# A two-layer attention kernel with routed experts: table products in one pass, division on transposed blocks, and a scatter that adds into the result

### What does this kernel compute?

```python
# layer 0: window attention with relative positions, then an MLP
attn = einsum('bqc,bkc->bqk', q * scale, k)
rel_h = einsum('bhwc,hkc->bhwk', r_q, Rh)      # per query row: a table of that row
rel_w = einsum('bhwc,wkc->bhwk', r_q, Rw)      # per query column: a table of that column
attn = softmax(attn + rel_h + rel_w)
x = shortcut + (attn @ v) @ proj_w + proj_b
x = x + gelu(layer_norm(x) @ fc1_w + fc1_b) @ fc2_w + fc2_b
# layer 1: causal attention, then a mixture of 8 experts, 2 of which take each token
t = t + attention(layer_norm(t))
combine = ...                                  # the two gates of a token, else 0
out = sum(combine[:, e:e+1] * (gelu(xn @ w1[e] + b1[e]) @ w2[e] + b2[e]) for e in range(8))
return t + out
```

### What was edited?

- **Table products.** `s_q` and `rel_w` become float32r. Each slot of `s_q` now holds q's high part, its low part and its high part again, against the table's high part, high part and low part, so that one product of one record stands for the float32 product. SP moves q with six transfers in place of two: four of the high part, and two of the low part, which DVE makes (`low_queries_a`). The table is loaded at the start in 16 pieces and split by ACT (`tables_set`) and DVE (`low_tables`); POOL fills the rest of `s_q` (`query_rows_set`).
- **Division.** `normalise_a` works as `normalise_b` does; POOL then puts the result in image order in `o_a` (`place_a`). PE may go on to the next group once the first transpose is done (`dn_a`, `dn_b`).
- **Counts.** The matmuls that count tokens per expert take bf16 operands.
- **Result.** The residual is stored to the result as soon as it is known (`store_t2`); each tile's scatter adds its rows there. `y_dram`, its loads and the closing additions are gone. Rows past the end point outside the result and are dropped.
- **Order.** All `step` and `last` lists are rewritten.

```diff
-            rel_w = sb("rel_w", [P, 2 * WS, P])
+            rel_w = sb("rel_w", [P, 2 * WS, P], F32R)
-            s_q = sb("s_q", [P, PAIRS, TOK])
+            s_q = sb("s_q", [P, PAIRS, TOK], F32R)
...
-        rel_loads = ((s_q[:, :, :], a["slot_rows_q"].unsqueeze(1).to_broadcast([P, PAIRS, TOK])),
-                     (rel_w[:, :, :], a["rel_tables"]))
+        rel_loads = [(q_rows_in, a["slot_rows_q"])]
+        for s in (0, SLOT):
+            for part, tables in zip(raw_tables, TABLES):
+                rel_loads += [(part[s + HD * n:s + HD * (n + 1)], a["rel_tables"][r:r + HD, tables])
+                              for n, r in enumerate((s, s, s, s + SLOT - HD))]
...
-                for e in range(2):
-                    sp.dma_start(s_q[SLOT * e:SLOT * e + HD, :, :], staged_a[:, e, :]).then_inc(q_in_a, 16)
+                for s in (0, SLOT):
+                    for r in (s, s + 2 * HD):
+                        sp.dma_start(s_q[r:r + HD, :, :].bitcast(F32), staged_a[:, s // SLOT, :]).then_inc(q_in_a, 16)
+                sp.wait_ge(ql_a, i + 1)
+                for s in (0, SLOT):
+                    sp.dma_start(s_q[s + HD:s + 2 * HD, :, :].bitcast(F32), low_q[:, s // SLOT, :]).then_inc(q_in_a, 16)
...
-                sp.dma_start(t2_dram[2 * i:2 * i + 2].rearrange("t p d -> p t d"), by_tile(x_4[:, :])).then_inc(t2_out, 16)
+                sp.dma_start(out[2 * i:2 * i + 2].rearrange("t p d -> p t d"), by_tile(x_4[:, :])).then_inc(t2_out, 16)
...
             def tile_out(t):
                 gp.wait_ge(y_sb, t + 1)
+                if t == 0:
+                    gp.wait_ge(t2_out, 16 * (B - 1))
+                if t == EARLY:
+                    gp.wait_ge(t2_out, 16 * B)
                 if t:
                     gp.wait_ge(y_sent[(t - 1) % 2], 16 * ((t - 1) // 2 + 1))
                 gp.indirect_dma_start(
-                    out=y_dram, out_offset=bass.IndirectOffsetOnAxis(
+                    out=out.rearrange("t p d -> (t p) d"), out_offset=bass.IndirectOffsetOnAxis(
                         ap=tile_x[t % RING][:, DEST:DEST + 1].bitcast(U32), axis=0),
-                    in_=y_out[t % 2][:, :], in_offset=None).then_inc(y_sent[t % 2], 16)
+                    in_=y_out[t % 2][:, :], in_offset=None, bounds_check=TOKENS - 1, oob_is_err=False,
+                    compute_op=ALU.add).then_inc(y_sent[t % 2], 16)
...
+            def low_queries_a(i):
+                dv.wait_ge(qh_a, i + 1)
+                if i:
+                    dv.wait_ge(q_even, i)
+                    dv.wait_ge(q_done, i)
+                dv.tensor_tensor(flat(low_q).bitcast(F32R), BANK_A[0:DC, 1], flat(staged_a[:, 0:2, :]),
+                                 ALU.subtract).then_inc(ql_a, 1)
...
-                    dv.stream_shuffle(den[:, :], src, [HD] * 32).then_inc(dn_a, 1)
+                    dv.transpose(turned, BANK_Z[:, 0:TOK]).then_inc(dn_a, 1)
                     dv.wait_ge(dn_a, done)
-                    dv.reciprocal(den[:, :], den[:, :]).then_inc(rc_a, 1)
+                    dv.reciprocal(sums, blocks[:, :, HD]).then_inc(rc_a, 1)
...
-            dv.wait_ge(t2_in, 16)
-            for q in range(4):
-                dv.wait_ge(y_in[q], 32)
-                now = slice(NT // 4 * q, NT // 4 * (q + 1))
-                after(dv.tensor_tensor(t2_all[:, now, :], t2_all[:, now, :], y_all[:, 0, now, :], ALU.add))
-                dv.tensor_tensor(t2_all[:, now, :], t2_all[:, now, :], y_all[:, 1, now, :], ALU.add).then_inc(mixed, 1)
```

More of the change, by code:

```diff
@@ L706, in step @@
                 for i in d:
+                    scatter(1)(i)
                     scatter(2)(i)
@@ L958, in step @@
                     queries_b(i)
+                    keys_b(i)
+                for i in d:
+                    gap_exps(i)
                 for i in a:
@@ L997, in step @@
                     exp_b(3)(i)
+                for i in b:
+                    channels_m(i)
+                for i in c:
                     exp_b(4)(i)
@@ L1381, in route_constants @@
                     dv.wait_ge(route_in, ROUTE_IN)
+                    after(dv.tensor_copy(before16[:, :], before[:, :]))
                     after(dv.tensor_reduce(lane[:, :], before[:, :], AX.X, ALU.add))
@@ L1515, in step @@
                 for i in b:
+                    reduce_a(1)(i)
+                for i in d:
+                    choose(i)
+                for i in b:
                     reduce_a(2)(i)
+                    route_constants(i)
                 for i in c:
@@ L1539, in step @@
                     reduce_b(2)(i)
+                for i in a:
+                    low_queries_a(i)
+                    low_keys_a(i)
+                for i in c:
                     reduce_b(3)(i)
@@ L1557, in step @@
                     spread_m(i)
-                    norm_m(i)
                 for i in a:
                     rel_columns(0)(i)
+                for i in d:
+                    tables(i)
+                for i in b:
+                    norm_m(i)
+                for i in c:
+                    normalise_b(0)(i)
+                for i in a:
                     rel_columns(1)(i)
                 for i in c:
-                    normalise_b(0)(i)
                     normalise_b(1)(i)
@@ L1568, in step @@
                     normalise_b(2)(i)
+                for i in a:
+                    rel_columns(3)(i)
+                    split_odd(i)
+                for i in c:
                     out_b(i)
@@ L1597, in last @@
                     reduce_b(2)(i)
+                tile_w1(1)
+                for i in c:
                     reduce_b(3)(i)
@@ L2078, in count @@
                 counts = routing(i)[1]
-                pe.matmul(counts, before[:, :], both[:, :, :].rearrange("p t e -> p (t e)"), start=True, stop=False)
+                pe.matmul(counts, before16[:, :], both[:, :, :].rearrange("p t e -> p (t e)"), start=True, stop=False)
                 pe.matmul(counts[:, NE:2 * NE], ones[:, :], both[:, 0, :], start=False, stop=False)
@@ L2146, in step @@
                 for i in b:
-                    warm(1)(i)
                     max_a(2)(i)
+                for i in d:
+                    count(i)
+                for i in b:
                     warm(2)(i)
@@ L2184, in step @@
                 for i in c:
+                    max_b_of(1)(i)
                     max_b_of(2)(i)
+                for i in b:
+                    attend_a(3)(i)
+                for i in c:
                     max_b_of(3)(i)
@@ L2244, in step @@
                     fc1(1)(i)
+                for i in c:
+                    output_b(i)
+                for i in b:
                     fc1(2)(i)
@@ L2313, in last @@
                 tile_fc1(0)(4)
+                for i in c:
+                    transpose_g(i)
                 tile_fc1(1)(4)
```

349 lines of the change are left out of this document (181 added, 168 removed).

### What does the profiler show before the change?

How to read it: one execution, slowest core, us unless ns; L and a number is a source line. 1 busy time by engine, 2 the same in 40 slices (tenths; PEclk the granted TensorE clock), 3 DMA queues, 4 the chain that set the end, 5 groups by cost and what they waited for, 6 DMA issues and landing times.

```text
span 856.4 us, 15650 instructions
## 1 busy us (share of the span) xinstructions
PE 737.3 (86%) x5694; PEld 647.3 (76%) x5694; DVE 448.4 (52%) x1073; ACT 333.1 (39%) x724; POOL 156.1 (18%) x306
## 2 busy tenths in 40 slices
PE   4688889989989988998998998878688999999990
PEld 3558778868868867886886887757577999999990
DVE  4355656857667683575767768353534222222213
ACT  6124354333433523344353452423273444444430
POOL 5010000121030220113103022012204121211210
PEclk9999999999999996899999998579798999999995
DMA  6702944931030212203012021955304111111117
GB/s 223 176 11 72 250 108 130 226 94 43 24 89 6 67 38 56 57 11 94 23 46 77 19 57 38 238 151 159 111 7 121 43 39 42 44 42 39 43 34 225
DMA packets 62049, 72.18 MB, mean 84 GB/s; under 512 B 6370, under 2 KB 52286, under 8 KB 61846
## 3 DMA queue, kind: packets, MB, share of 16 engines
q1 hardware_dynamic: 58566, 64.17, 27.7%
q0 software_dynamic: 3408, 7.02, 2.7%
HBM read 27.26 MB, written 23.17 MB: 59 GB/s over the span
## 4 chain that ended last, share of the span: by engine, by line
PE 73%; DVE 9%; DMA 6%; issue 5%; ACT 4%; SPq 1%; POOL 1%; another core or an unknown queue 1%; DVEq 0%; POOLq 0%; ACTq 0%
PE ps L2129 8%; PE ps L1819 7%; PE ps L2112 6%; PE ps L2113 6%; PE ps L1777 5%; PE ps L1778 5%; PE ps L1971 4%; PE ps L1944 4%; PE ps L1995 3%; PE ps L1896 3%; PE ps L1910 3%; DVE max_rows_a L1260 2%; PE ps L2034 2%; DMA q_rows_a<-max_at 2%; PE ps L1863 2%
## 5 line engine op out<-in xcount | busy, mean ns | idle before, releaser
L2112 PE MATMUL ps<-rows_t,w_tile 97*128 97x128 f32 x468 | 91.4, 276 | 3.3 <-DVE rows_t L1488 3.3
L2113 PE MATMUL ps<-rows_t,w_tile 96*128 96x128 f32 x468 | 90.5, 274 | 0.0
L2129 PE MATMUL ps<-w_exp,hid_t 128*128 x468 | 84.2, 331 | 2.3 <-DVE y_out L1496 1.4
L1479 DVE COPY w_tile<-w_exp 96x768 f32 x39 | 21.7, 556 | 120.3 <-PE ps L2113 102.1
L1328 DVE TENSOR_REDUCE max_b<-ps 128x3 f32<-128x384 f32 x96 | 48.6, 549 | 68.9 <-PE ps L2012 67.9
L1819 PE MATMUL ps<-s_q,rel_w 128*128 128x96 f32 x512 | 79.5, 314 | 3.0 <-DMA s_q<-staged_a 1.2
L2129 PEld LDWEIGHTS ps<-w_exp,hid_t 128*128 128x128 f32 x468 | 76.4, 193 | 3.5 <-issue 3.5
L1819 PEld LDWEIGHTS ps<-s_q,rel_w 128*128 128x128 f32 x512 | 74.3, 203 | 5.1 <-issue 2.7
L2112 PEld LDWEIGHTS ps<-rows_t,w_tile 97*128 97x128 f32 x468 | 72.4, 191 | 5.2 <-DVE rows_t L1488 5.1
L881 ACT ACTIVATE probs_a<-ps 98x392 f32<-98x392 f32 x96 | 47.9, 499 | 70.1 <-PE ps L1899 68.3
L2113 PEld LDWEIGHTS ps<-rows_t,w_tile 96*128 96x128 f32 x468 | 70.8, 191 | 0.0
(11 more groups left out here) (229 smaller groups left out, 1633.0 us busy)
## 6 DMA issues: line engine op xcount, KB each, us to landing
xs_dram<-blank SPq DMA_DIRECT2D x32, 388.0 KB, 8.6
w_exp<-in_e_w SPq DMA_DIRECT2D x16, 576.0 KB
ks_a<-staged_a SPq DMA_DIRECT2D x32, 192.0 KB
qs_b<-staged_b SPq DMA_DIRECT2D x32, 192.0 KB
ks_b<-staged_b SPq DMA_DIRECT2D x32, 192.0 KB
tile_x<-xs_dram SPq DMA_DIRECT2D x39, 97.0 KB
w_exp<-y_dram SPq DMA_DIRECT2D x8, 384.0 KB, 6.7
rel_w<-in_rel_tables SPq DMA_DIRECT2D x1, 1792.0 KB, 9.6
```

What stands on the lines that cost most here:

```text
L2112: pe.matmul(dst, w1_tile[t % 2][:, 0, cols], rows_t[t % 2][:, 0, :], start=True, stop=False)
L2113: ins = pe.matmul(dst, w1_tile[t % 2][0:DC, 1, cols], rows_t[t % 2][0:DC, 1, :], start=False, stop=True)
L2129: ins = pe.matmul(TILE_Y[:, 0:D], hid_t[t % 2][:, f, :], w_exp[:, bass.ds(e, 1), 2 * MLP + f * D:2 * MLP + (f + 1) * D].rearrange("p e d - ...
```

### How long did it take before?

| what | value |
|---|---|
| median of 3 runs | 863.15 us (858.99 to 865.65) |
| profiled execution | 858.26 us, span 856.4 us |
| busy share | PE 86%, PEld 76%, DVE 52%, ACT 39%, POOL 18% |
| mean granted TensorE clock | 0.933 of full speed |
| start of the nine steps' main part | about 42 us |
| closing part | from about 591 us |

### Did it help?

The edit saved 3.7% of the run time.

The changed kernel takes 824.9 us (median of 4 runs, 815.68 to 827.8), before 861.07 (4 runs, 850.67 to 865.65): ratio 0.9632, 95% interval 0.9567 to 0.9697. The ratio and its interval are taken from the fast runs alone, so the ratio is not the quotient of the two medians. The forecast was 822, and within 803 to 846.

What follows compares the result with a forecast made beforehand. PE was taken as the bound (73% of the span), with DVE setting the pace at step starts. -26 - 17 - 3 + 5 = -41 gives 817 from the profiled 858.26, or 822 us against the median; range 803 to 846.

Steps and rivals of the forecast that it cites:

- its own signs: Expected in the trace: products under 0.2 us, steps 65 us, tiles 4.85 apart, end 3 to 4 after last issue.
- Table products, -26: Seven steps: one-record products save PE 3.7 us a step, -26 us in all, between -14 and -33.
- their further savings become a wait there: Steps, behind the maxima's transposes: sixteen products take 1.9 us inside the transfer's 3.24, so PE waits for the rest.
- The end, -17: End of the span: without closing loads and additions it ends near 839.7 instead of 856.4, between -14 and -18 us.
- Nothing follows the last scatter but its landing: End of the span: only the adding scatter's landing remains, taken as 3.3 us after its issue.
- The closing part, -3: 591 to 660 us: the new order sets work between tiles where PE idles 17 us; -3, between 0 and -8.
- tiles follow each other by 4.85 us, so up to that nothing waits: Tiles: each scatter must land before the next starts, so landings up to 4.85 us cost nothing.
- The scatter that adds becomes the bound: Rival, tiles: landing after 6.2 us makes 38 tiles wait 1.35 us each, 876 us in all; chance 0.10.
- Start, +5: Start: 15 more transfers and table splitting delay the first products to 28 to 35 us; +5, between 0 and +9.
- Division and counts, nothing: Steps: POOL's copies, about 1 us, are paid by the dropped 1.75 us reciprocal; bf16 counts save PE nothing that counts.
- Products do not get cheaper: Rival, steps: products stay at 0.22 and 0.34 us, only 3 us gained over seven steps, 845 us; chance 0.08.
- The clock falls more often: Rival, steps: the lower clock comes in all six full steps instead of two, 854 us; chance 0.10.

Runs made afterwards that it cites:

- Experiment 5: Changed kernel with tables and stacked queries in plain fp32 again, two records a product: ratio to before 0.9928, profiled execution 848.53 us.
- experiment 11: Kernel before, with SP holding the transfers of layer 0's queries back until layer 1's keys have landed: ratio to before 0.9921.
- Experiments 1 and 4: First: changed kernel with six tile buffers for four, 805.27 us, ratio 0.9404. Second: kernel before with the new end alone, 868.56 us, ratio 1.0104.

### Why was the prediction right, and where it was not?

The time lies close to the forecast, but by its own signs the prediction fails in the second half: tiles came 5.4 us apart instead of 4.85, and the span ended 7.6 us after the last scatter's issue instead of 3 to 4. That the sum fits is luck in part; the terms follow.

**Table products, -26: the size was about right, the step as a whole gave more.** The products cost 0.095 to 0.115 and 0.11 to 0.145 us, where 0.09 and 0.15 were taken. Inside a group both cost 0.11: the extra of the column products, kept in the forecast, is gone. The prediction's estimate from the Trainium skill ("TensorE: Matmul & The Clock Gate", LDWEIGHTS), 107 ns, is nearer to this than the figures taken, though L1899's 75 ns stays below it. Experiment 5 prices the products in the new order at 3.3 us a step, where 3.7 were forecast: 20 over the six steps that hold them, 25 in the timed runs. The step that failed here is "their further savings become a wait there": only one of six steps waits for the maxima at all, 0.48 us instead of over 1. In the other five, sixteen products and the wait for `rel_sum` take 3.05 us, which is as long as the transfer: in the last step, where no product stands there, the scores start 3.07 us after the transposes (525.51 to 528.58). PE does not wait for q's low part at the row products; the 0.51 us there is for ACT's `v_a`.

**What was missed in the steps.** The wait for layer 1's keys was said to stay. It shrank, from 11.9 to 2.8 us over seven steps, and the transfers of q, which had followed the keys at once, now start 4 us later; experiment 11 shows that this makes about half of it. Together, 20 + 9 = 29 us. Most of the rest of the 46.7 is clock. Over the seven steps the granted clock was at its lower level, 1.2 GHz, for 68.3 us before and for 30.7 after; half of the 37.6 us between them, 19 us, is an estimate of what that is worth. Before, one full step ran at the lower level for 20.5 us.

```profile
328.07 0.27 PE L1995 MATMUL ps<-mask_q,ident 128*128 128x256 bf16 x1 [2.23 <-issue]
```

```profile
329.00:349.50 20.50, 20.50 (x163) 16.63 (x162) 9.93 (x22) 5.94 (x18) 0.00 (x0) 0.50 0.00 1
```

The level came 0.9 us after the end of PE's 2.23 us wait for the keys and stayed while PE was fully busy: 78.2 us for that step where the next took 68.6. In the changed kernel the six steps with products have stretches of 3.4 us alone.

```profile
360.40:363.80 3.40, 3.40 (x11) 2.31 (x10) 2.89 (x14) 0.04 (x1) 0.00 (x0) 0.50 0.00 0
```

The last of the seven steps, which has no products, differs as much: 73.5 us with 37.5 at the lower level before, 64.1 with 13.7 after (us, PE, PEld, DVE, ACT, POOL; clock, DMA share, GB/s). The prediction had counted it as a second full step.

```profile
513.20:586.70 73.50, 60.71 (x428) 50.80 (x428) 40.22 (x100) 23.59 (x58) 11.15 (x23) 0.74 0.48 130
```

```profile
480.20:544.30 64.10, 51.85 (x425) 43.02 (x424) 35.00 (x91) 22.48 (x56) 14.09 (x32) 0.89 0.51 146
```

The profiled execution after was lucky in this: the six other profiles with the same steps have 44.4 to 58.0 us at the lower level and take 453.7 to 460.7 us for the seven, about 8 us more, and the medians differ by 36 us, not 42.6. What keeps the clock up is not shown. The kernel before with the shorter wait for the keys (experiment 11) has no stretch above 6.8 us in its full steps, but 37.5 us in the last of the seven, as before; and each of these is a single profile.

**The end, -17: it gave 12.6.** The landing was about right: 3.3 forecast, 3.5 the median, 2.7 for the last scatter. The estimate from the Trainium skill ("DMA: Bandwidth & Descriptors", Latency and other measured facts) had made it 4.3, and the trace does not bear that out. The failed step is "Nothing follows the last scatter but its landing". POOL's drain follows it, 5.9 us behind the scatter's own 1.55, and the span 0.2 later: 7.6 us after the issue instead of 3.6. It stood in the trace of before from 835.84 to 842.91, under cover of the loads that the change removed, and no view of busy times shows it.

**The closing part, -3: it lost 12.5.** The step that failed is "tiles follow each other by 4.85 us, so up to that nothing waits". It looked at one chain from scatter to scatter, and left out the second reader of `y_sent`: SP's load into the buffer that the scatter still reads. That chain had 1.6 us to spare (7.3 - 5.7), 0.55 of them needed for the register loads, and it grew by 1.7: 1.2 of landing, and 0.5 that the bounds check, on which the prediction has no word, puts ahead of the scatter. The rival "The scatter that adds becomes the bound" had the right place and sign, but the wrong chain and so the wrong point: not at 5.9 us, but by estimate from some 2.9 on (with the check 1.1 us are to spare, and 2.3 + 1.1 - 0.55 = 2.9). With six buffers the piece is 242.9 us, 6.4 below before: the -3, with bounds 0 to -8, holds as soon as the load is not late. Experiments 1 and 4 show both halves.

**Start, +5: 4.3 for the piece to the first fc2, where the forecast by pieces is +1.3.** The first products came at 32.2 us (forecast 28 to 35) and took 7.3, where 8 were put. The size is luck: the 10.84 us of before were not all "at the lower clock". Their records follow each other by 0.21 us up to 28.7 us, where the trace's first granted level stands, 1.00, and by 0.11 and 0.16 from there on. After, all 32 come at 0.21 us, and the first level on record is 1.00 at 49.8 us; ahead of it the trace has none. The 3.7 us that the second image's products were to give in this piece do not show.

**Division and counts, nothing:** POOL's three copies of a group take 0.64 us, where 1 was put. Those of the last group:

```profile
392.06 0.64 POOL L619 COPY o_a<-hid 128x196 f32<-128x196 f32 x3 [1.72 <-DVE hid L1344]
```

They end at 392.70, and `output_a` (L2011) starts at 393.12 without a wait. The cover is 0.4 us thick, and no run took it away.

**Products do not get cheaper** is excluded by the rows, 0.11 us a product, and by experiment 5. **The clock falls more often** did not come as a cost: in the six steps with products the lower level lasted 17 us after and 31 before. The total of the two profiles was right because 15.5 us that the closing part missed, 4.4 at the end and 3.0 in the first piece met 24.5 more in the steps: 9 at the keys and, by estimate, some 18 of clock, less 2 of the products.

### What carries over to other kernels?

When an operation gets slower, list all who wait on its semaphore, not its successor alone: here the one that decided was the reload of a buffer that the slow transfer still read, and two more buffers gave 20 us. When the tail of a program is removed, look for what had ended behind it unseen, in instructions that no busy time counts. And make the sum by pieces between marks that both traces have: a total that fits can hide terms that are off by 10 to 20 us with opposite signs.

### What did the runs show of the hardware?

- An indirect scatter of 128 rows of 768 bytes that adds takes POOL 1.55 us and lands after 3.5; one that overwrites 0.95 to 0.98 and 2.3. A bounds check changes neither, but the scatter starts 0.50 us later behind what it waits for (0.78 instead of 0.28).
- 96 columns of float32r against a stationary tile of 128 x 128 take 0.11 us a product in a group, side by side or 16 elements apart. In float32, with two records to a product, it was 0.22 side by side and 0.34 at 16 apart.
- POOL's drain at the end of a program lasts 5.9 us from the end of its last instruction, in every profile here, behind scatters of either kind and with the scatter landed at the drain's start or not.
- Two transfers into 16 rows of on-chip memory, issued right behind four others, made these land after 3.3 to 4.5 us, where 3.0 to 3.7 came with the two held back (steps two to seven). In the changed kernel as many bytes into a scratch in the main memory left the landing at 2.6 to 2.7.
- A wait of PE in front of an instruction with a dynamic index costs more than its own length, 0.55 and 0.61 us in the two tiles of the chain: the register loads, otherwise done ahead, come into the open.
